# An EMA and mixture-of-experts kernel: six chunks mixed on TensorE, other tile lists and other issue orders

## What was changed

- For the first six chunks TensorE forms the mix as a sum of three matmuls in PSUM, with diagonal matrices that ScalarE makes once from the identity; VectorE drops its two mix operations and one of its two silu operations there, and x is added by a matmul in `turn_s`.
- The last early list is made after batch 7 in place of batch 6, so 41 tiles in place of 33 are in early lists.
- An expert's region holds 64 tiles, a power of two, so its number is a shift of the row's address: one register load a tile, and three VectorE operations fewer per list.
- ScalarE's step of a chunk is split into its four parts, with a table for each; the closing is split in two.
- w1 has five buffers (four before), the outputs four (two before); 14 matmuls of the identity stand ahead of the first expert tile.
- The tails are blanked one by one between loads of tiles 28 to 36, and the tables of order are new: 18 answers stand among the scatters (8 before).

```diff
-CAP = NT + 1
-SPARE = E * CAP
...
+CAP = 2 * NT
+SPARE = E * CAP - E
...
-PHASE = [2, 3, 4, 5, 6]
+PHASE = [2, 3, 4, 5, 7]
...
-XR, WR, YR, GR = 37, 4, 33, 4
...
 SW = D + E + 1
 
+AHEAD = 3
...
-S_AT = {6: 2, 7: 3, 8: 6, 9: 7, 10: 9, 11: 11, 12: 13, 13: 16, 14: 16, 15: 21}
-C_AT = {4: 3, 5: 6, 6: 10, 7: 14, 8: 18, 9: 21, 10: 25}
+
+S_AT = {6: 0, 7: 1, 8: 4, 9: 7, 10: 8, 11: 11, 12: 13, 13: 16, 14: 20, 15: 23}
+Q_AT = {6: 1, 7: 1, 8: 4, 9: 6, 10: 9, 11: 10, 12: 15, 13: 16, 14: 24, 15: 25}
+H_AT = {8: 0, 9: 2, 10: 3, 11: 3, 12: 8, 13: 10, 14: 12, 15: 16}
+T_AT = {7: 1, 8: 1, 9: 4, 10: 7, 11: 9, 12: 11, 13: 13, 14: 15, 15: 19}
+X_AT = {5: 3, 6: 3, 7: 6, 8: 6, 9: 10, 10: 11, 11: 17, 12: 19, 13: 20, 14: 25, 15: 27}
+C_AT = {4: 1, 5: 5, 6: 10, 7: 15, 8: 20, 9: 26, 10: 27}
 WTS_AT = 36
...
-TURN = {2: [0, 1], 3: [2, 3, 4, 5], 4: [6, 7]}
-
-
-Y_AT = [52, 52, 55, 57, 58, 58, 61, 63, 64, 64, 65, 65, 67, 69]
-Z_AT = [54, 56, 57, 60, 62, 63, 64, 64, 65, 68, 69, 70]
-O_AT = {0: 61, 1: 61, 2: 61, 3: 65, 4: 65, 5: 65, 6: 68, 7: 68, 8: 68}
...
-A_AT = [0, 0, 4, 6, 11, 16, 16, 18, 24, 28, 31, 35, 39, 43, 45, 51]
-EARLY = {16: [0], 17: [1], 40: [2], 42: [3], 44: [4], 45: [5], 47: [6], 58: [7]}
-P_AT = {0: 47, 1: 49, 2: 51, 3: 54, 4: 57, 5: 59, 6: 60, 7: 61, 8: 64, 9: 66, 10: 67, 11: 68}
+TURN = {1: [0, 1], 2: [2, 3], 3: [4, 5], 4: [6, 7]}
+
+HEAD = 6
+
+WARM0 = 14
...
+Y_AT = [53, 54, 55, 55, 56, 58, 59, 60, 61, 65, 68, 68, 68, 69, 70, 70]
+Z_AT = [55, 56, 58, 59, 61, 62, 64, 65, 66, 68, 70]
+R_AT = [58, 60, 62, 63, 64, 66, 67, 69]
+T0_AT = [28, 28, 30, 30, 31, 31, 34, 36]
+O_AT = {0: 62, 1: 62, 2: 67, 3: 67, 4: 67, 5: 68, 6: 69, 7: 69, 8: 69, 9: 70}
...
+A_AT = [0, 0, 2, 7, 12, 15, 17, 20, 24, 28, 32, 34, 42, 42, 55, 56]
+EARLY = {17: [0], 20: [1, 2], 23: [3], 24: [4], 26: [5], 28: [6], 30: [7], 34: [8], 38: [9], 45: [10, 11], 52: [12], 55: [13], 56: [14], 58: [15], 63: [16, 17]}
+P_AT = {0: 53, 1: 54, 2: 55, 3: 57, 4: 59, 5: 60, 6: 62, 7: 63, 8: 64, 9: 66, 10: 68, 11: 69, 12: 70, 13: 70}
...
+        def summed(a):
+            return (bank_x, bank_y[1])[a % 2][:, 0:CH]
...
+            return lists[at:at + 1, p:p + 1]
+
+        def expert_of(at):
+            return nc.s_assert_within(at >> XBITS, 0, E - 1, skip_runtime_bounds_check_because="rows lie below E * CAP * P")
...
-            def clear_tails():
-                sp.wait_ge(tails_ready, 1)
-                for e in range(E):
-                    end, = load_value(ENG.SP, tails[0:1, e:e + 1], (e + 1) * CAP * P - P,
-                                      "an expert's rows end a tile ahead of the next expert's")
-                    sp.dma_start(xs_dram[bass.ds(end, P), :], blank[:, e, :]).then_inc(tail_clear, 16)
+            def clear_tail(e):
+                if e == 0:
...
-                    if p == NPH:
-                        clear_tails()
                     sp.wait_ge(list_ready, p + 1)
-                own_w, = load_value(ENG.SP, entry(p, n, 1), (E - 1) * WS,
-                                    "an expert's number, kept to E - 1 by a minimum on the chip")
+                at[n], = load_value(ENG.SP, entry(p, n), NROWS - P, "rows of a tile, counted on the chip")
+                own_w = expert_of(at[n]) * WS
...
+                if a < HEAD:
+                    act.wait_ge(vp_ready, a + 1)
+                else:
+                    act.wait_ge(v_ready, a + 1 - HEAD)
+                if a - 2 < HEAD:
+                    at_least(act, s_ready, a - 1)
+                else:
...
-            def step(i):
-
-                if i + 2 < NCH:
+            def head(i):
+
+                if i + 2 >= HEAD:
                     scale_h1(i + 2)
-                if i + 1 < NCH:
-                    tanh_v(i + 1)
+                tanh_v(i + 1)
+                for e in TURN.get(i - 1, []):
+                    move_w2(e)
                 squares(i)
                 if i >= 1:
...
+            act.wait_ge(const, 4)
+            act.wait_ge(prep, 6)
+            for k, by in ((2, om[:, 0:1]), (0, cf[:, 0:1]), (1, cf[:, 1:2])):
+                act.activation(mix[k][:], ident[:], ACT.Copy, scale=by).then_inc(mix_ready, 1)
             tanh_v(0)
...
+                for i in range(HEAD - 1, NCH + 1):
+                    if H_AT.get(i + 2) == n and i + 2 >= HEAD + 2:
+                        scale_h1(i + 2)
+                    if T_AT.get(i + 1) == n and i + 1 >= HEAD + 1:
+                        tanh_v(i + 1)
+                    if Q_AT.get(i) == n and i >= HEAD:
+                        squares(i)
+                    if X_AT.get(i - 1) == n and i - 1 >= HEAD - 1:
+                        second(i - 1)
...
+            def sum_v(a):
+
+                if a == 0:
+                    pe.wait_ge(mix_ready, 3)
+                pe.wait_ge(h1_ready, a + 1)
+                at_least(pe, s_ready, a - 1)
+                pe.matmul(summed(a), mix[2][:], x_sb[:, a * CH:(a + 1) * CH], start=True, stop=False)
+                pe.matmul(summed(a), mix[0][:], h[a % 2][:, 0, :], start=False, stop=False)
+                pe.wait_ge(h2_ready, a + 1)
+                pe.matmul(summed(a), mix[1][:], h[a % 2][:, 1, :], start=False, stop=True).then_inc(vp_ready, 1)
...
+                if a < 2:
+                    pe.wait_ge(s_ready, a + 1)
                 for i in range(2):
+                    if a < HEAD:
+                        pe.matmul(tiles_s[a % 2][:, i, 1:SW], x_sb[:, a * CH + i * P:a * CH + (i + 1) * P], cr[:],
+                                  start=True, stop=False)
+                    if i == 0 and a >= 2:
+                        pe.wait_ge(s_ready, a + 1)
                     last = pe.matmul(tiles_s[a % 2][:, i, 1:SW], s[a % 2][:, i * P:(i + 1) * P], cr[:],
-                                     start=True, stop=True)
+                                     start=a >= HEAD, stop=True)
...
+            def warm(k):
+                for _ in range(k):
+                    pe.matmul(bank_z[1][:, 0:P], ident[:], ident[:], start=True, stop=True)
...
+            warm(WARM0)
...
+                if a < HEAD:
+                    dve.scalar_tensor_tensor(s[a % 2][:], th[a % 2][:], 1.0, summed(a), ALU.add, ALU.mult)\
+                        .then_inc(s_ready, 1)
+                    return
                 dve.scalar_tensor_tensor(p[:], th[a % 2][:], 1.0, v[a % 2][:], ALU.add, ALU.mult).then_inc(p_ready, 1)
...
-                link(dve.tensor_scalar(addr[:], addr[:], at_n, None, ALU.add))
-                dve.tensor_scalar(lists[:, p, 0:1], addr[:], float(P), None, ALU.mult)
-                expert_of(own[:], addr[:])
-                dve.tensor_scalar(lists[:, p, 1:2], own[:], float(E - 1), float(WS), ALU.min, ALU.mult)\
-                    .then_inc(list_ready, 1)
...
+                dve.tensor_scalar(lists[:, p:p + 1], addr[:], at_n, float(P), ALU.add, ALU.mult).then_inc(list_ready, 1)
```

More of the change, by code:

```diff
@@ L28 @@
 MAGIC = 1.5 * 2 ** 23
-CAP = NT + 1
-SPARE = E * CAP
-NROWS = (SPARE + E) * P
+CAP = 2 * NT
+SPARE = E * CAP - E
+NROWS = E * CAP * P
+XBITS = (CAP * P).bit_length() - 1
+assert 1 << XBITS == CAP * P and (E - 1) * CAP + NT + 1 <= SPARE
 W = D + 1
@@ L141, in ema_moe_kernel @@
         t2, p = sb("t2", [P, CH]), sb("p", [P, CH])
+        mix = [sb(f"mix{k}", [P, P]) for k in range(3)]
         sq, ss, rs_a = sb("sq", [P, 2, 2, D + 1]), sb("ss", [P, 2, 2]), sb("rs_a", [P, 2, 2])
@@ L159, in ema_moe_kernel @@
         place_n = sb("place_n", [P, NPH])
-        fits, addr, own = sb("fits", [P, NPH * E]), sb("addr", [P, 1]), sb("own", [P, 1])
+        fits, addr = sb("fits", [P, NPH * E]), sb("addr", [P, 1])
         taken = sb("taken", [P, NPH, E])
@@ L164, in ema_moe_kernel @@
         vv2, dv2, hit2 = sb("vv2", [P, NC * E + 2]), sb("dv2", [P, NC * E + 1]), sb("hit2", [P, NC * E + 2])
-        addr2, own2 = sb("addr2", [P, 1]), sb("own2", [P, 1])
-        lists = sb("lists", [P, NPH + 1, 2], i32)
+        addr2 = sb("addr2", [P, 1])
+        lists = sb("lists", [P, NPH + 1], i32)
         tails = sb("tails", [1, E], i32)
@@ L178, in ema_moe_kernel @@
         w2s = xb[:].rearrange("p t d -> p (t d)")
-        o_sb = [sb(f"o_sb{k}", [P, 2, D]) for k in range(2)]
+        o_sb = [sb(f"o_sb{k}", [P, 2, D]) for k in range(OR)]
         st_d, ve_d = sb("st_d", [P, 2, 6]), [sb(f"ve_d{k}", [P, 4]) for k in range(2)]
@@ L192, in ema_moe_kernel @@
         tiles_s = [bank_s[k][:, 0:2 * SW].rearrange("p (i w) -> p i w", i=2) for k in range(2)]
+        def summed(a):
+            return (bank_x, bank_y[1])[a % 2][:, 0:CH]
         def turned(e):
-            return (bank_z + bank_y)[e % 4]
+            return (bank_z + bank_y)[e % 3]
         prm_in, row_in, rw_in, b_in = sem("prm_in"), sem("row_in"), sem("rw_in"), sem("b_in")
@@ L203, in ema_moe_kernel @@
         const, setup = sem("const"), sem("setup")
+        mix_ready, vp_ready = sem("mix_ready"), sem("vp_ready")
         pa_tanh, prep, rwc_ps = sem("pa_tanh"), sem("prep"), sem("rwc_ps")
@@ L223, in ema_moe_kernel, with entry @@
```

(139 more changed lines are left out.)

4 lines of the change are left out of this document (1 added, 3 removed).

## The computation

```python
def reference(x, ...):                  # x: 4 x 1024 x 128, float32
    # per channel: two decaying sums along the sequence (an EMA kernel, here through an FFT), and x * omega
    y = silu(ema(x) + x * omega)
    x = layernorm(x + y)
    # 8 experts, 2 per token
    logits = flat @ router_w.T + router_b
    topk_vals, topk_idx = top_k(logits, 2)
    topk_w = softmax(topk_vals)
    for e in range(8):
        cw = sum(where(topk_idx == e, topk_w, 0.0))
        y = gelu(flat @ w1[e].T + b1[e]) @ w2[e].T + b2[e]    # 128 -> 512 -> 128
        out = out + y * cw
    return layernorm(x + layernorm(out + x) * ln_w + ln_b)
```

## The kernel as it stood

| | |
|---|---|
| median of 3 runs | 281.25 us (281.23 to 283.19) |
| profiled execution | 281.75 us, span 280.0 us |
| PE busy | 183.1 us (65%) |
| DVE busy | 154.4 us (55%) |
| ACT busy | 162.4 us (58%) |
| POOL busy | 169.9 us (61%) |
| PE in 160 to 180 us | 19.74 of 20 us busy |
| first indirect scatter / last | 18.8 us / 137.6 us |
| first indirect answer / last | 58.7 us / 251.4 us |
| last gather of answers issued | 260.80 us |

### Its profile

One profiled execution on the slowest core, in us unless ns is written; L12 is line 12 of the kernel. 1 busy time (PEld: TensorE's weight loads), 2 busy tenths in 40 slices (PEclk: granted clock), 3 DMA queues, 4 the chain that ended last, 5 costly groups with the idle time before them and its releaser, 6 DMA issues.

```text
span 280.0 us, 6216 instructions
## 1 busy us (share of the span) xinstructions
PE 183.1 (65%) x1451; PEld 173.1 (62%) x1451; DVE 154.4 (55%) x686; ACT 162.4 (58%) x646; POOL 169.9 (61%) x191
## 2 busy tenths in 40 slices
PE   0236635977697769999709999999799538810000
PEld 0225634876587769898709999989798438710000
DVE  5899999279899937149300000000684946796630
ACT  3332732686678756776506677667689538952320
POOL 6046674057888888777777777770486727563120
PEclk9999995599999989999977999999999876975555
DMA  5804745344375554777547777667686776532210
GB/s 121 347 14 113 186 115 150 94 125 123 84 212 157 147 162 119 205 188 206 157 113 216 220 206 231 195 207 224 197 271 187 223 222 177 145 99 81 56 45 11
DMA packets 37373, 44.44 MB, mean 159 GB/s; under 512 B 5603, under 2 KB 25323, under 8 KB 37083
## 3 DMA queue, kind: packets, MB, share of 16 engines
q1 hardware_dynamic: 33019, 35.16, 45.7%
q0 software_dynamic: 4320, 8.89, 9.0%
HBM read 31.99 MB, written 12.04 MB: 157 GB/s over the span
## 4 chain that ended last, share of the span: by engine, by line
PE 22%; DVE 18%; DMA 17%; POOL 12%; issue 11%; ACT 9%; SPq 6%; POOLq 0%; ACTq 0%; DVEq 0%
PE bank_z L573 9%; DMA xs<-slots_in 9%; PE bank_y L582 8%; POOL slots_in L373 6%; ACT gt L454 4%; DVE h L656 4%; POOL answers L382 3%; SPq L234 2%; PE bank_x L565 2%; POOL rs_a L392 2%; DMA yg<-answers 2%; DMA slots_in<-blank 2%; DMA out<-o_sb 2%; DMA slots_in<-xw,slots 1%; SPq L292 1%
## 5 line engine op out<-in xcount | busy, mean ns | idle before, releaser
L573 PE MATMUL bank_z<-xT_sb,w_now 128*128 128x128 f32 x568 | 84.5, 295 | 6.6 <-ACT xT_sb L447 6.4
L382 POOL DMA_INDIRECT answers<-y_sb,xs x71 | 69.6, 980 | 20.2 <-issue 15.2
L582 PE MATMUL bank_y<-w,gt 128*128 x568 | 80.4, 287 | 1.8 <-ACT gt L454 1.8
L454 ACT ACTIVATE gt<-bank_z,w_now 128x128 f32<-128x128 f32 x284 | 80.8, 375 | 0.0
L573 PEld LDWEIGHTS bank_z<-xT_sb,w_now 128*128 128x128 f32 x568 | 74.6, 205 | 9.1 <-ACT xT_sb L447 8.4
L373 POOL DMA_INDIRECT slots_in<-xw,slots x64 | 64.1, 1002 | 21.0 <-issue 16.6
L582 PEld LDWEIGHTS bank_y<-w,gt 128*128 128x128 f32 x568 | 72.7, 200 | 3.3 <-issue 2.4
L447 ACT ACTIVATE xT_sb<-bank_x 128x128 f32<-128x128 f32 x71 | 19.7, 277 | 48.6 <-PE bank_x L565 47.2
L866 DVE SCALAR_TENSOR_TENSOR z<-yg,wts,xw 128x128 f32<-128x128 f32 x32 | 9.9, 350 | 53.7 <-DMA yg<-answers 42.6
L402 POOL TENSOR_TENSOR rs_d<-ve_d,power 128x4 f32<-128x4 f32 x17 | 17.8, 1046 | 35.2 <-ACT sqz L470 19.5
L565 PE MATMUL bank_x<-ident,xs 128*128 128x128 f32 x71 | 20.9, 294 | 19.4 <-DMA xs<-slots_in 19.4
(11 more groups left out here) (122 smaller groups left out, 228.1 us busy)
## 6 DMA issues: line engine op xcount, KB each, us to landing
w_now<-in_w1b SPq DMA_DIRECT2D x71, 258.0 KB
xs<-slots_in SPq DMA_DIRECT2D x71, 64.5 KB
yg<-answers SPq DMA_DIRECT2D x16, 256.0 KB, 3.8
xb<-in_w2n SPq DMA_DIRECT2D x2, 1024.0 KB, 8.4
out<-o_sb SPq DMA_DIRECT2D x16, 128.0 KB, 1.9
x_sb<-in_xT SPq DMA_DIRECT2D x3, 512.0 KB, 7.2
answers<-y_sb,xs POOLq DMA_INDIRECT x71
slots_in<-xw,slots POOLq DMA_INDIRECT x64, 3.0
```

The lines of the kernel that those rows point to most:

```text
L382: pool.indirect_dma_start(out=y_dram, out_offset=bass.IndirectOffsetOnAxis(ap=xs[n % XR][:].bitcast(i32)[:, D:D + 1], axis=0), in_=y_sb[n ...
L454: last = act.activation(gt[n % 2][:, cols], bank_z[n % 2][:, cols], ACT.Gelu, bias=w1_now[n % WR][:, FF + c:FF + c + 1])
L573: last = pe.matmul(bank_z[n % 2][:, cols], w1_now[n % WR][:, cols], xT_sb[n % 2][:], start=True, stop=True)
L582: pe.matmul(yb, gt[n % 2][:, c * P:(c + 1) * P], w2[:, bass.ds(e + c * P, P)], start=(c == 0), stop=False)
```

## Expected

TensorE and GpSimd's queue share the bound, then GpSimd alone: 17.5 + 203 + about 9 us idle gives the last answer near 230, plus a tail of about 26 makes 256, one more for new stops 257 us; range 249 to 267.

## Timing with the edit

Run time went down by 8.1%.

The changed kernel took 257.69 us (median of 4 runs, 257.41 to 258.62) against 281.24 us (278.95 to 283.19) of the kernel before: a ratio of 0.9194, 95% interval 0.9132 to 0.9255. The profiled span fell from 280.0 to 255.8 us, 24.2 us.

What follows compares the result with a forecast made beforehand.

Steps and rivals of the forecast that it cites:

- GpSimd's queue of 203 us, with 9 us of idle: Whole span to the last answer: 171 us DMAs, 15 us chunk roots, 17 us closing roots; from 17.5 us, ends near 230.
- GpSimd rules: After TensorE's stops shrink, GpSimd's queued DMAs and roots set the time up to the last answer, near 230 us.
- the same rule for the last 42 us before the last answer: In the closing too, GpSimd's queued work was taken to set the time, with 14 closing roots, about 17 us, counted.
- the tail: Behind the last answer: 28.6 us before, about 26 us with the split closing and one gather less.
- TensorE works through most of the 8.1 us stop ahead of tile 33: At 146 us: eight more tiles need no last scatter, so most of TensorE's 8.1 us wait goes.
- the first scatter comes at 17.5 us and the first tile 3 us earlier: Head: VectorE loses some 1.2 us a chunk, so first scatter at about 17.5 us, first expert tile about 3 us earlier.
- GpSimd's wait of 12.0 us falls to about 5 us: At 57.8 us: squares stood behind expert tiles 0 to 2; placed a tile or two earlier, the wait shrinks to about 5 us.
- more w1 and output buffers take the later waits of 3 to 5 us away: Later tiles: with five w1 buffers and four output buffers, waits of 3 to 5 us mostly go.

## Looking back

### Why the prediction was right in its time, and wrong in part of its way

The forecast was 257 us within 249 to 267 us, and 257.69 us were measured. The main cause of the 23.6 us is that GpSimd waits less, while its work stayed the same (169.9 us busy before, 169.6 after): between its first scatter and its last answer its waits of over half a microsecond fell from 37.1 to 17.3 us, and the last answer came 21.3 us earlier. The closing's 17 roots took 57.7 us in place of 71.0, and they began 10.7 us earlier, at 188.0 us in place of 198.8. With the closing's tables of before and two output buffers put back into the changed kernel it took 267.8 us, 10.5 us more, with roots over 70.1 us again; with the early lists ending at 33 tiles again it took 262.1 us, 4.8 us more.

- The step that GpSimd's queue of 203 us, with 9 us of idle, gives the last answer near 230 us. It came at 230.1 us, but the two terms were both off and cancel by luck. The waits were 17.3 us, and without them the stretch from the first scatter to the last answer is 195 us. The 203 us counted 14 of the closing's roots and all 16 of the chunks' roots ahead of the last answer; 12 and 13 stand in that stretch.
- The step that GpSimd rules. For the stretch from 48 to 185 us the reason is shown: 16 more roots on GpSimd there, about 10 us of work, made 266.3 us, 9 us more, while TensorE was not delayed before they took effect. The Trainium skill says in Perfetto Trace Analysis, section Optimization Strategy, that a kernel may have "multiple regimes, where the most-contended engine changes over time". The trace agrees: up to 185 us GpSimd goes from one DMA to the next, and from 190 to 240 us VectorE is the busiest, 89% of the time against GpSimd's 63%.
- The step that failed is the same rule for the last 42 us before the last answer. From the first root at 188 us GpSimd waits there for squares or for VectorE's variances ahead of 7 of 12 roots, 9.4 us in all, which alone is the idle time that the sum had for the whole stretch; behind the last answer it waits another 10.3 us. Most rounds are 3.4 to 3.7 us long: root 1.1 us, layernorm, statistics and variances about 2.1 us on VectorE, root again, and VectorE fills the time of the root with its sums. Only in the five rounds with two answers is GpSimd itself full. The forecast would have missed the price of the closing's order and buffers, since it gave the closing only the tail (28.6 us to 26; measured 25.7) and the loss of waits of 3 to 5 us. Measured, that part of the change was the largest, 10.5 us, and two output buffers alone, with stores placed for them, cost 5.6 us.
- The step that TensorE works through most of the 8.1 us stop ahead of tile 33. It did: the wait for rows fell from 19.4 to 2.6 us in all, and tile 33 started 8.2 us earlier. With the stop put back the kernel took 4.8 us more (6.2 us in its profiled execution, where TensorE was 7.6 us late), as GpSimd's backlog covered some of a late TensorE.
- The step that the first scatter comes at 17.5 us and the first tile 3 us earlier, as 1.2 us a chunk leave VectorE. Measured 17.9 us and 3.9 us. Yet three operations a chunk put back on VectorE, 6.7 us more of busy time, cost only 2.5 us: the term is smaller than its operations. Tile 32 started only 0.2 us earlier than before: TensorE had stopped 5.0 us for the choice of experts on VectorE, which had waited for a root in GpSimd's queue, and ten more answers stand among the scatters (last scatter at 139.6 us against 137.6).
- The step that GpSimd's wait of 12.0 us falls to about 5 us, as ScalarE's squares stand a tile or two earlier. It was 6.2 us, but another one: for the rows that VectorE computes, and no longer for the squares. The forecast left the clock out: in the kernel before, the tiles ahead of these squares ran at the lower level (eight matmuls 2.07 us, granted clock 0.55), and in the changed one at the upper (1.16 us, 0.96), behind 4.3 us of matmuls of the identity. How much of the shorter wait is the new place of the squares and how much the clock was not tried.
- The step that more w1 and output buffers take the later waits of 3 to 5 us away. For w1 at most in part: with four buffers the kernel took 260.1 us, 2.7 us more, and no wait for rows was over 1.0 us. The later waits of 3 to 4 us did not return, so something else of the change removed them; which part was not tried.

The four parts undone one at a time (closing 10.5, lists 4.8, VectorE's work 2.5, w1 2.7 us) add up to 20.5 of about 22.6 us, but each is known only to about 2 us and they need not add up. So what the rest is worth, the 14 matmuls ahead of the first tile and the single register load among it, stays open.

### What to carry to other kernels

Add up the work of each queue by stretches, not over the whole span: the same engine may be full in one stretch and wait in the next, where another engine, or a ring between the two, sets the pace. Count such a ring's rounds and read its round time from the trace before a total is trusted; a sum that takes its waits as one lump can hit the time because two errors cancel. A wait of an engine that feeds a backlog is worth less than its length only as far as the backlog lasts (here some 2 of 7.6 us), and work put into a full queue costs nearly all of its own (here 9 of 10 us).

### What the runs showed that was not expected

- Two indirect DMAs follow each other on GpSimd at 1.27 us in this kernel, scatters and answers alike; a root of 0.72 us between them makes 1.90 us, as about 0.2 us go ahead of the next DMA. The same root with 128x4 elements took 1.10 us.
- A missing output buffer can cost more than a store's flight. In the changed kernel the store of 128 KB lands 2.6 us after issue at the median. With two output buffers and the stores placed for them one result waited 7.7 us, since its store stood in SP's program behind a gather that waited for the last answers, and was issued at about 233.3 us, some 3 us before the wait ended.
- VectorE's own work and the ring of root and variances are equally long in the closing, 3.44 and 3.48 us, so a faster root alone would probably not shorten a round; this was not tried.
